# One-core recurrence with a score fold: logistic nodes of |d|, the fold issued behind R's products, and other products of zeros

**Profiler page.** How to read it: one execution, slowest core, us unless ns; L and a number is a source line. 1 busy time by engine, 2 the same in 40 slices (tenths; PEclk the granted TensorE clock), 3 DMA queues, 4 the chain that set the end, 5 groups by cost and what they waited for, 6 DMA issues and landing times. The chain is left out here.

```text
span 580.4 us, 19441 instructions
## 1 busy us (share of the span) xinstructions
PE 557.9 (96%) x6331; PEld 446.0 (77%) x6331; DVE 413.3 (71%) x2867; ACT 354.0 (61%) x1440; POOL 47.4 (8%) x101
## 2 busy tenths in 40 slices
PE   6999879999999999999999999999999999999987
PEld 3555436778888888888888888888888888888875
DVE  2456555777777878787877787878787877777763
ACT  2335645556666666666666666666666666666654
POOL 1000000010101010101010101010101010101010
PEclk9555569999999999999999999999999999999999
DMA  8000000000000000000000000000000000000000
GB/s 228 17 2 1 0 0 3 2 3 2 3 6 3 6 3 7 3 7 3 6 3 6 3 6 3 7 3 7 2 6 3 6 3 7 2 7 3 8 2 10
DMA packets 7507, 5.84 MB, mean 10 GB/s; under 512 B 1216, under 2 KB 6896, under 8 KB 7408
## 3 DMA queue, kind: packets, MB, share of 16 engines
q1 hardware_dynamic: 6784, 4.57, 2.8%
q10 hardware_dynamic: 528, 0.03, 0.1%
q0 software_dynamic: 96, 0.00, 0.0%
HBM read 3.55 MB, written 1.05 MB: 8 GB/s over the span
## 5 line engine op out<-in xcount | busy, mean ns | idle before, releaser
L470 ACT ACTIVATE th<-bank 128x32 f32<-128x32 f32 x255 | 51.3, 201 | 145.4 <-PE bank L696 145.4
L938 DVE TENSOR_TENSOR_SCAN CC<-th,DE 128x16 f32<-128x16 f32 x510 | 115.3, 226 | 0.5 <-issue 0.5
L728 PE MATMUL bank<-f,hid 128*128 128x128 f32 x512 | 112.9, 302 | 1.0 <-ACT hid L492 0.6
L497 ACT ACTIVATE GF<-Z,cst 64x32 f32<-64x32 f32 x255 | 105.4, 413 | 11.7 <-DVE Z L989 2.5
L942 DVE SCALAR_TENSOR_TENSOR DE<-CC,yh 128x40 f32<-128x40 f32 x509 | 81.9, 203 | 27.2 <-DVE yh L1005 0.5
L938 DVE TENSOR_TENSOR_SCAN C<-th,DE 128x16 f16<-128x16 f32 x255 | 49.3, 193 | 73.0 <-ACT th L470 68.3
L633 PE MATMUL bank<-xnT,f1p 128*128 128x128 f16 x1024 | 99.2, 219 | 0.2 <-ACT hid L492 0.2
L696 PE MATMUL bank<-Tf,v 128*128 128x32 f32 x510 | 99.3, 277 | 0.0
L685 PE MATMUL bank<-Tf,nv 128*128 128x32 f32 x510 | 98.9, 276 | 0.0
L492 ACT ACTIVATE hid<-bank,b1T 128x128 f32<-128x128 f32 x256 | 94.4, 369 | 5.7 <-PE bank L633 4.8
L694 PE MATMUL bank<-GF,cst 128*128 128x32 f32 x510 | 95.3, 269 | 0.0
(11 more groups left out here) (135 smaller groups left out, 827.3 us busy)
## 6 DMA issues: line engine op xcount, KB each, us to landing
x_tok<-in_x_dram SPq DMA_DIRECT2D x4, 256.0 KB, 4.3
f<-in_L_ffn_W_dram SPq DMA_DIRECT2D x1, 1024.0 KB
out_dram<-acc SPq DMA_DIRECT2D x16, 64.0 KB
w<-in_L_attn_W_dram SPq DMA_DIRECT2D x3, 64.0 KB, 3.9
cst<-shape_constants_dram SPq DMA_DIRECT2D x1, 148.5 KB, 2.5
wfg<-in_L_conv_Wf_dram ACTq DMA_DIRECT2D x1, 8.0 KB, 2.3
wfg<-in_L_conv_Wg_dram ACTq DMA_DIRECT2D x1, 8.0 KB, 2.3
bhc<-in_L_conv_bh_dram POOLq DMA_DIRECT2D x1, 0.1 KB, 3.4
```

Source lines behind the costliest of these rows:

```text
L470: act.activation(th[p][:, 0:W4, 1], psS[p][:, 0:W4], ACT.Tanh, bias=-K0 / 2, scale=0.5 / WS).then_inc(th_ready, 1)
L497: act.activation(GF[p][0:NODES, :], Z[p][0:NODES, :], ACT.Tanh, bias=half_nodes, scale=half_nodes).then_inc(f_ready, 1)
L728: mm = pe.matmul(psO[e % 2][:, 0:D], hid[u % 2][:, :], f2[:, u, :], start=(half == 0), stop=(half == HH - 1))
L938: return dve.tensor_tensor_scan(flat[0], flat[1], flat[2], 0.0, ALU.mult, ALU.add)
```

**Timings so far.**

- runs: 575.26, 577.03, 580.84 us; median 577.03
- profiled execution: 582.32 us, its span 580.4 us
- TensorE busy, weight loads busy: 96%, 77% of the span
- VectorE, ScalarE, GpSimd busy: 71%, 61%, 8%
- mean granted TensorE clock: 0.941 of full speed
- transfers: 8 GB/s over the span

**Task.**

```python
x = _L0_conv_ref(x, ...)                     # self-attention over the 256 positions, residual
t = _to_tokens(x)
t = t + _L1_attn_ref(_ln_t(t), v, W1, W2, W3)
t = t + _L1_ffn_ref(_ln_t(t), Wr, br, W1, b1, W2, b2)   # top 2 of 8 experts, hidden 256, gelu

def step(carry, ht):                         # _L1_attn_ref: a scan over the 256 tokens
    H_prev, H_prev_tilde = carry             # the last 5 inputs and the last 5 outputs
    temp = jnp.tanh(H_prev @ W1 + (ht @ W2)[:, None, :] + H_prev_tilde @ W3)
    w_t = jax.nn.softmax(temp @ v, axis=1)   # over the 5 of the window
    ht_hat = jnp.sum(H_prev_tilde * w_t, axis=1)
    ht_tilde = ht + jax.nn.relu(ht_hat)
```

**Patch.** Six things change in the steps; the rest follows from them.
- The nodes become logistic functions of |d|. The constants are 56 weighted nodes on a grid and 8 that are always 1, each with a weight that takes off the sum of the weights before it (`node_constants`); ScalarE computes `A` = |d| with an Abs from PSUM, waits for that Abs, and takes the tanh of `A` with a bias by partition and a constant scale. `Z` on VectorE goes, and so do the offset `K0`, the memsets of `GF` and `Z`, and one tanh ahead of the first step. The tanh now covers 24 columns; the last 8 are constants, copied once to both halves of `GF`.
- On ScalarE, Abs and nodes follow the relu at once; gelu comes behind them.
- On TensorE, the fold moves from behind the six products of `hp` to right behind R's, and waits on `f_ready` alone.
- -v's product moves from between C's and R's to ahead of C's.
- The product of 256 columns of zeros ahead of the fold goes; one of 128 columns comes between C's and R's.
- Steps without a unit get five products of zeros instead of four, and the first step with a unit gets three.

```diff
+RUN = 8
+SPREAD = 19.0
 def node_constants():
-    a = np.exp(np.log(1e-8) + NODE_H * np.arange(NODES)).astype(np.float32)
-    h = np.float32(NODE_H)
-    return a, h, float(np.sum(float(h) * np.tanh(a.astype(np.float64))))
+    u = np.linspace(-SPREAD, SPREAD, NODES - NODES // RUN)
+    h = u[1] - u[0]
+    t = np.full(NODES, 80.0)
+    w = np.zeros(NODES, np.float32)
+    owed = 0.0
+    at = 0
+    for j in range(NODES):
+        if j % RUN < RUN - 1:
+            t[j] = np.log1p(np.exp(u[at]))
+            w[j] = WS * h / 2 / (1 + np.exp(-u[at]))
+            owed += float(w[j])
+            at += 1
+        else:
+            w[j] = -owed
+            owed += float(w[j])
+    return t, w
...
-    c[0:NODES, P:2 * P] = h * np.float32(WS)
-    c[0:NODES, 2 * P] = a / 2
+    c[0:NODES, P:2 * P] = w[:, None]
+    c[0:NODES, 2 * P] = t / 2
...
+    c[0:NODES, 2 * P + 1 + E:] = 1.0
...
-        Z = pair("Z", [P, W4])
+        A = pair("A", [NODES, W4 - B])
...
-            act.wait_ge(z_ready, 1)
-            act.wait_ge(g_ready, 1)
-            act.activation(GF[1][0:NODES, :], Z[1][0:NODES, :], ACT.Tanh, bias=half_nodes, scale=half_nodes).then_inc(f_ready, 1)
...
-                        act.activation(th[p][:, 0:W4, 1], psS[p][:, 0:W4], ACT.Tanh, bias=-K0 / 2, scale=0.5 / WS
+                        act.activation(th[p][:, 0:W4, 1], psS[p][:, 0:W4], ACT.Tanh, scale=0.5 / WS
                                        ).then_inc(th_ready, 1)
-                        act.activation(GF[p][:, 0:W4 - B], psS[p][:, B:W4], ACT.Relu, bias=K0 * WS, scale=-1.0
-                                       ).then_inc(g_ready, 1)
+                        act.activation(GF[p][:, 0:W4 - B], psS[p][:, B:W4], ACT.Relu, scale=-1.0)
+                        act.activation(A[p][:, :], psS[p][0:NODES, B:W4], ACT.Abs).then_inc(a_ready, 1)
+                        act.wait_ge(a_ready, n)
+                        act.activation(GF[p][0:NODES, 0:W4 - B], A[p][:, :], ACT.Tanh, bias=half_nodes, scale=0.5 / WS
+                                       ).then_inc(f_ready, 1)
...
-                    if chain and not first:
-                        act.wait_ge(z_ready, n + 1)
-                        act.wait_ge(g_ready, n + 1)
-                        act.activation(GF[p][0:NODES, :], Z[p][0:NODES, :], ACT.Tanh, bias=half_nodes, scale=half_nodes).then_inc(f_ready, 1)
...
+                        pe.matmul(psS[p][:, 0:W4], nv32[:, :], Tf[1 - p][:, B:W5], start=True, stop=False)
                         relu = [bc(C16[p][:, :, 1]), bc(R2[p][:, :])]
                         pe.wait_ge(r1_ready, n)
                         product(in5(psA[p][:, 0:W5]), w3w, relu, False, False, ALL_PRODUCTS[:2])
-                        pe.matmul(psS[p][:, 0:W4], nv32[:, :], Tf[1 - p][:, B:W5], start=True, stop=False)
+                        keep_busy(psS[p], 128, 1)
                         pe.wait_ge(r2_ready, n)
                         product(in5(psA[p][:, 0:W5]), w3w, relu, False, True, ALL_PRODUCTS[2:]).then_inc(projected, 1)
-                        h_products(k, i, q)
-                        keep_busy(psS[p], 256, 1)
-
-                        pe.wait_ge(g_ready, n)
                         pe.wait_ge(f_ready, n)
                         pe.matmul(psS[p][:, 0:W4], fold_w, GF[1 - p][:, :], start=False, stop=False)
+                        h_products(k, i, q)
...
-                        keep_busy(psA[q], 256, 4)
+                        keep_busy(psA[q], 256, 5)
+                    if k == 1 and i == LEAD:
+                        keep_busy(psA[q], 256, 3)
...
-                    dve.memset(GF[q][:, :], 0.0).then_inc(init, 1)
-                    dve.memset(Z[q][:, :], 1.0).then_inc(z_ready if q == 1 else init, 1)
...
-            dve.tensor_copy(GF[1][:, :], g_init).then_inc(g_ready, 1)
+            dve.tensor_copy(GF[0][:, :], g_init).then_inc(init, 1)
+            dve.tensor_copy(GF[1][:, :], g_init).then_inc(f_ready, 1)
...
-                        dve.scalar_tensor_tensor(Z[p][:, 0:W4 - B], th[p][:, B:W4, 1], -1.0,
-                                                 th[p][:, B:W4, 1], ALU.mult, ALU.max).then_inc(z_ready, 1)
```

More of the change, by code:

```diff
@@ L63 @@
 LIN = NODES
-NODE_H = (np.log(22.0) - np.log(1e-8)) / (NODES - 1)
+RUN = 8
+SPREAD = 19.0
 def node_constants():
-    a = np.exp(np.log(1e-8) + NODE_H * np.arange(NODES)).astype(np.float32)
-    h = np.float32(NODE_H)
-    return a, h, float(np.sum(float(h) * np.tanh(a.astype(np.float64))))
+    u = np.linspace(-SPREAD, SPREAD, NODES - NODES // RUN)
[14 more added lines that the diff above has]
+    return t, w
 def shape_constants():
-    a, h, _ = node_constants()
+    t, w = node_constants()
     c = np.zeros((P, 2 * P + 1 + E + W4), np.float32)
@@ L84, in shape_constants @@
         c[:, 2 * P + 1 + E + j * B:2 * P + 1 + E + (j + 1) * B] = np.log(OLD - j) * WS
+    c[0:NODES, 2 * P + 1 + E:] = 1.0
     return c
 def build(nc, x, Wf, bf, Wg, bg, Wh, bh, Wv, bv, gamma, v, W1, W2, W3, Wr, br, F1, b1, F2, b2, consts, out):
-    K0 = node_constants()[2]
     x_tok_dram = x.rearrange("b h w c -> b (h w) c").rearrange("b (u p) c -> p (b u) c", p=P)
@@ L239, in build @@
         crit_ready = sem("crit_ready")
-        z_ready = sem("z_ready")
+        a_ready = sem("a_ready")
         r1_ready = sem("r1_ready")
         r2_ready = sem("r2_ready")
-        g_ready = sem("g_ready")
         f_ready = sem("f_ready")
@@ L867, in _ @@
                     initial_state()
-            dve.wait_ge(init, 9)
-            dve.tensor_copy(GF[1][:, :], g_init).then_inc(g_ready, 1)
+            dve.wait_ge(init, 6)
+            dve.tensor_copy(GF[0][:, :], g_init).then_inc(init, 1)
+            dve.tensor_copy(GF[1][:, :], g_init).then_inc(f_ready, 1)
             dve.wait_ge(ht_done, B)
```

**Estimate beforehand.** The chain score, Z, nodes, fold, v was taken to bound the 1.83 us period. Terms -22.9 + 1.8 + 2.3 + 0.3 + 0.7 = -17.8 us, set against the 577.0 median, gave 559 us, range 551 to 569.

**Outcome.** The kernel now needs 4.2% less time.

The changed kernel takes 556.02 us (median of four), the kernel before 578.93 (median of four); the ratio is 0.958 with a 95% interval of 0.949 to 0.968.

What follows compares the result with a forecast made beforehand.

Steps and rivals of the forecast that it cites:

- What bounds the kernel, and the new period: Attention step: chain score, Z, nodes, fold, v sets 1.83 us; then R, Tf, v sets 1.73, saving 0.09 a period, 22.9 us.
- The 0.10 that f16 loads lose behind an f32 pair: TensorE's six products behind the fold: v's load could start at 1.28 after the score instead of 1.18.
- acc's copy: ScalarE in steps copying acc: 0.15 more ahead of gelu, Tf late by 0.12 in 15 tiles, 1.8 us back.
- the fifth product of zeros: TensorE in 22 steps without a unit: at most 0.08 each, 1.8 us; 0.3 us taken as cost.
- a late expert sum: VectorE's slack ahead of the next score shrinks by 0.09, so this shows now and then: 0.7 us back.
- Nodes: ScalarE's nodes' tanh: starts 0.39 behind the score, lasts 0.30, ends at 0.69 (0.58 to 0.88) instead of 1.04.
- The fold's new place, -v's move: TensorE's order: fold at 0.81 behind R's, in time by 0.07; -v's 0.21 covered in plain steps, nothing to gain.
- Step with b2: TensorE, 15 steps: zeros add some 0.06 and the 0.09 is not gained, 2.3 us back; period some 2.1.
- the ScalarE rival: ScalarE's row of five operations takes the fold's place: period 1.89, 18 us slower, 595 us; chance 0.07.
- The rival with 0.06: TensorE's clock falls with too few zeros: 0.4 us more a step, 100 steps make it 599 us; chance 0.06.
- The sentence of the Trainium skill: TensorE's clock: "the default state is throttled, and activity releases the throttle"; by that rule alone, 599 us.
- The argument against it: TensorE's clock: the 128 columns removed are about the share by which the step shortens.

Runs made afterwards that it cites:

- e1: Changed kernel with TensorE's order and zeros put back as before; only ScalarE's and VectorE's part of the change stays: 554.03 us, ratio 0.963.
- e3: Changed kernel with the fold put back behind the six products of hT, without the 256 columns of zeros: 555.00 us, ratio 0.962.
- e6: Changed kernel with -v's product put back between C's and R's, the 128 columns of zeros behind it: 599.58, 698.18, 735.89 and 787.91 us.
- e4: Changed kernel with three more Abs, results unused, on ScalarE between Abs and the wait for it: 555.30, 558.66, 674.10 and 663.60 us.
- e7: Changed kernel with no zeros between C's and R's (673.43 to 727.22 us), 256 columns there (553.95 to 563.66), or four zero products without a unit (558.37 to 753.39).
- e11: Changed kernel with four zero products in steps without a unit, none in the first with one, and b2's product on 128 rows: 551.29 us, ratio 0.955.
- e9: The kernel of e1 with b2's product on 128 rows instead of 8, the added rows being zeros: 554.77 us.

**Why the prediction was right.**

559 us were predicted, 556.02 measured; of the steps, 17.8 us less were predicted and 21.5 measured. That the whole time comes so near is in part luck: the kernel before took 577.03 in the runs that the sum was set against and 578.93 in all four, and the part ahead of the steps moves by more than the 3 us between the two figures. The steps are the test.

*What bounds the kernel, and the new period.* Right. The first chain (score, Z, nodes, fold, v) gave way, and v's load now stands 0.05 behind Tf. In the mean of the first 20 periods a step takes 1.725 now and took 1.82 before, so 0.095 was saved where 0.09 was taken: 1.2 us over the 239 steps without b2. The 0.10 that f16 loads lose behind an f32 pair came too (0.24 at 303.19 against 0.14), so TensorE reaches v's load just as Tf allows it. Of the 3.7 us that the steps gained beyond the sum, this is 1.2; 1.8 are acc's copy, 0.3 the fifth product of zeros, which cost nothing, and the rest, some 0.4, is late work on VectorE: 0.7 was taken for a late expert sum, and the seven long steps cost some 0.3 more than those before, if that is what they are.

*Nodes.* Start 0.38, end 0.69 behind the score, 0.31 long: foreseen 0.39, 0.69 and 0.30. The price of Abs (0.18) and of ScalarE's wait on itself (0.04) were as in the rows chosen for them.

*The fold's new place, -v's move.* Taken as worth nothing in time and worth nothing (e1, e3). What the prediction missed is that they are tied to the zeros: with these between C's and R's, -v's old place costs 0.05 a step (e6). -v was priced at 0 without the zeros beside it: in a plain step its move hides the zeros.

*Step with b2.* Foreseen 2.10, measured 2.10.

*Acc's copy.* 1.8 us were put against it, and nothing was lost. ScalarE's timeline in such a step, whose score's tanh starts at 198.65 and the next one at 200.38:

```profile
199.03 0.32 ACT L485 ACTIVATE GF<-A,cst 64x24 f32<-64x24 f32 x1
199.25 0.24 ACT L493 COPY acc<-bank 128x128 f32<-128x128 f32 x1
...
199.68 0.20 ACT L453 ACTIVATE Tf<-bank 128x40 f32<-128x40 f32 x1
```

The next operation starts 0.22 behind the nodes' start, not at their end, so Tf was in time, 0.26 behind R's load (199.42) as in a plain step. This term was mis-sized, and with it the ScalarE rival, whose upper bounds took each operation for as long as its row. e4 shows how much room overlap and the wait leave.

*Clock.* The rival with 0.06 did not set the median, but it is there in two of ten executions, at a price of 0.7 to 1.0 us a step, by the profiles of e6 and e7, instead of the 0.4 taken. The estimate counted how long single products take at 1.2 GHz; at that level TensorE's whole list is the bound, not the chain (v's load 0.21 behind Tf). The sentence of the Trainium skill cited there was the warning that counted: without the zeros, four executions of four are long. The argument against it, that a shorter step makes up for fewer columns, looked at plain steps only, and the three falls that have a profile came at or behind a longer step.

**What to carry to other kernels.**

A product that sits last in line need not be moved if its operand can be made early: find who produces the operand and what that waits for, and the order on the bounding engine may then be free. When zeros hold a clock up, run the kernel often, since only some executions fall, and look at the odd steps as well as at the plain one: the zeros of every step matter (four falls of four without them), and the falls seen stand at or behind a long step. Padding b2's product paid in any case, 5.9 us of steps (446.0 in the changed kernel, 440.1 in e11). Compare such kernels by the length of the loop in the trace when the part ahead of it varies by 10 us from one execution to the next.

**What the hardware showed.**

A product on 8 rows between products on 128 rows cost TensorE 0.20 us ahead of it and 0.12 behind: 0.42 from f's first load to b2's and 0.41 to the next in e1, against 0.22 and 0.29 in e9, where b2's operands have 128 rows. And once TensorE's clock had fallen to 1.2 GHz in the three profiles with a fall, it stayed there for the rest of the steps, although TensorE then shows as busy all the time (528.00 of 528.00 us with four products). The fall came at or one step behind a single step of 2.06 to 2.13 us, but other steps of that length passed at 1.00 in the same profiles. The kernel before has 15 steps of 2.04 or 2.05 and did not fall in the profile shown, and no execution of it on record took more than 584.23 us.
